# A fused network on one core: the attention layer's moments by aggregates, its keys and queries normalised on ScalarE

### What does this kernel compute?

```python
def _L1_attn_ref(input_sequence, Wk, bk, gk, betak, Wq, bq, gq, betaq, Wv, bv, gv, betav):
    EPS = 1e-05
    def _proj_ln(x, W, b, g, beta):
        y = jnp.einsum('blc,cd->bld', x, W) + b
        mu = jnp.mean(y, axis=-1, keepdims=True)
        var = jnp.var(y, axis=-1, keepdims=True)
        return (y - mu) * jax.lax.rsqrt(var + EPS) * g + beta
    values = _proj_ln(input_sequence, Wv, bv, gv, betav)
    k = _proj_ln(input_sequence, Wk, bk, gk, betak)
    q = _proj_ln(input_sequence, Wq, bq, gq, betaq)
    scores = jnp.einsum('blc,bLc->blL', k, q)
    attn = jax.nn.softmax(scores, axis=-1)
    out = jnp.einsum('blL,bLc->blc', attn, values)
    return out + input_sequence

x = x + 0.5 * _L1_ffn_ref(_layernorm(x), ...)   # attention of 16 heads, then one of 4 experts for each token
x = x + _L1_attn_ref(_layernorm(x), ...)        # the layer of the change
x = x + 0.5 * _L1_ffn_ref(_layernorm(x), ...)
```

### What was edited?

The seven small VectorE operations that put together mean and variance of twelve rows become twelve `bn_aggr`. GpSimd adds the epsilon and works out the offset, minus mean times reciprocal deviation. ScalarE normalises keys and queries (eight tiles of 128x128 a pass) with scale and offset; VectorE keeps the four tiles of the values. The slot numbers stay as they are. The transposes of keys and queries wait for ScalarE's semaphore.

```diff
@@ GpSimd
                     if (p := due("a_rawrs", g)) is not None:
                         pool.wait_ge(V.var12, p + 1)
+                        pool.tensor_tensor(ve12[:, :], mv12[:, :, 1], epsilon12[:, :], ALU.add).then_inc(V.ve12, 1)
+                        pool.tensor_tensor(minus12[:, :], mv12[:, :, 0], negative12[:, :], ALU.mult)
+                        pool.wait_ge(V.ve12, p + 1)
                         pool.tensor_tensor(rs12[:, :], ve12[:, :], half12[:, :], ALU.pow).then_inc(V.rstd12, 1)
+                        pool.wait_ge(V.rstd12, 2 * p + 1)
+                        pool.tensor_tensor(off12[:, :], minus12[:, :], rs12[:, :], ALU.mult).then_inc(V.rstd12, 1)
@@ ScalarE, after a_exp and before a_kc in the slot
+                    for t in range(TP):
+                        if (p := due(f"a_norm{t}", g)) is not None:
+                            act.wait_ge(V.rstd12, 2 * p + 2)
+                            for k in range(2):
+                                u = 3 * t + k
+                                last = act.activation(RAW[:, t, k, :], RAW[:, t, k, :], ACT.Identity,
+                                                      scale=rs12[:, u:u + 1], bias=off12[:, u:u + 1])
+                            last.then_inc(V.normkq, 1)
@@ TensorE
                             at = AT_BANK[f"a_kT{h}", p]
-                            pe.wait_ge(V.norm12, 4 * p + 4)
+                            pe.wait_ge(V.normkq, 4 * p + 4)
                             turn(room(at), RAW[:, :, h, :], V.kqT)
@@ VectorE
-                            dve.wait_ge(V.rstd12, p + 1)
-                            for k in range(3):
-                                u = 3 * t + k
-                                last = dve.tensor_scalar(RAW[:, t, k, :], RAW[:, t, k, :], mean12[:, u:u + 1],
-                                                         rs12[:, u:u + 1], ALU.subtract, ALU.mult)
-                            last.then_inc(V.norm12, 1)
+                            dve.wait_ge(V.rstd12, 2 * p + 1)
+                            u = 3 * t + 2
+                            dve.tensor_scalar(RAW[:, t, 2, :], RAW[:, t, 2, :], mv12[:, u, 0:1], rs12[:, u:u + 1],
+                                              ALU.subtract, ALU.mult).then_inc(V.norm12, 1)
                     if (p := due("a_rawst", g)) is not None:
-                        link = Link(dve, V.link_b, p, 6, TP)
-                        dve.wait_ge(V.link_b, 6 * p + TP)
-                        dve.tensor_tensor(dif12[:, :], st12[:, :, 1], st12[:, :, 4], ALU.subtract)
-                        dve.tensor_tensor(mean12[:, :], st12[:, :, 1], st12[:, :, 4], ALU.add)
-                        link(dve.tensor_tensor(var12[:, :], st12[:, :, 2], st12[:, :, 5], ALU.add))
-                        dve.tensor_tensor(dif12[:, :], dif12[:, :], dif12[:, :], ALU.mult)
-                        dve.tensor_scalar(mean12[:, :], mean12[:, :], 0.5, None, ALU.mult)
-                        link(dve.tensor_scalar(var12[:, :], var12[:, :], 1.0 / P, LN_EPS, ALU.mult, ALU.add))
-                        dve.scalar_tensor_tensor(out=ve12[:, :], in0=dif12[:, :], scalar=0.25, in1=var12[:, :],
-                                                 op0=ALU.mult, op1=ALU.add).then_inc(V.var12, 1)
-                        link.close()
+                        dve.wait_ge(V.link_b, TP * p + TP)
+                        for u in range(12):
+                            last = dve.bn_aggr(mv12[:, u, :], st12[:, u, :])
+                        last.then_inc(V.var12, 1)
```

More of the change, by code:

```diff
@@ L517, in program @@
         gains = sb("gains", [P, 6])
-        dif12, mean12, var12 = (sb(f"{k}12", [P, 12]) for k in ("dif", "mean", "var"))
+        mv12 = sb("mv12", [P, 12, 2])
+        epsilon12, negative12, minus12, off12 = (sb(f"{k}12", [P, 12]) for k in ("epsilon", "negative", "minus", "off"))
         ve12 = sb("ve12", [P, 12])
@@ L669, in program @@
             var12 = sem("attn_var12")
+            ve12 = sem("attn_ve12")
+            normkq = sem("attn_normkq")
             rstd12 = sem("attn_rstd12")
@@ L1070, in _ @@
             pool.memset(half12[:, :], -0.5).then_inc(consts_done, 1)
+            pool.memset(negative12[:, :], -1.0).then_inc(consts_done, 1)
+            pool.memset(epsilon12[:, :], LN_EPS).then_inc(consts_done, 1)
             pool.memset(half[:, :], -0.5).then_inc(consts_done, 1)
@@ L1075, in _ @@
             pool.memset(STM[:, :, :], 0.0).then_inc(consts_done, 1)
-            pool.wait_ge(consts_done, 6)
+            pool.wait_ge(consts_done, 8)
             run_phases(pool, {"ffn": ffn, "linear": linear}, layers())
@@ L1339, in layers @@
                 return slot
-            act.wait_ge(consts_done, 6)
+            act.wait_ge(consts_done, 8)
             act.activation(spare[:, :], half[:, :], ACT.Identity)
```

### What did one profiled run look like?

The page is one execution under the profiler, slowest core; times in us unless marked ns, Lnnn a source line. Parts: engine busy times, 40 slices in busy tenths (PEclk is TensorE's granted clock), DMA queues, the critical chain, the costliest instruction groups (busy, mean ns, idle before and its releaser), DMA issues.

```text
span 1300.0 us, 29810 instructions
## 1 busy us (share of the span) xinstructions
PE 1079.8 (83%) x10496; PEld 704.9 (54%) x10496; DVE 936.3 (72%) x3057; ACT 810.6 (62%) x1818; POOL 653.2 (50%) x679
## 2 busy tenths in 40 slices
PE   3799999998545777989999999999999998997772
PEld 3566666666411232645656556565565664564561
DVE  5468778866455657678998999999999877772321
ACT  3666656644511555777767777677787787777441
POOL 5334444445740124265665756657566465444543
PEclk8699989998655876999999999999999999999776
DMA  8100000000032223343443433434333344322333
GB/s 268 34 2 2 2 2 2 3 2 1 13 107 79 75 76 104 108 153 110 130 126 112 135 114 115 127 114 134 114 114 126 120 151 130 124 86 93 100 99 88
DMA packets 116338, 116.70 MB, mean 90 GB/s; under 512 B 9288, under 2 KB 100040, under 8 KB 116040
## 3 DMA queue, kind: packets, MB, share of 16 engines
q1 hardware_dynamic: 103336, 76.41, 19.0%
q0 software_dynamic: 11008, 36.81, 8.8%
q10 hardware_dynamic: 1848, 1.57, 0.4%
HBM read 73.01 MB, written 42.15 MB: 89 GB/s over the span
## 4 chain that ended last, share of the span: by engine, by line
PE 54%; DVE 20%; issue 8%; POOL 6%; ACT 6%; DMA 4%; SPq 1%; ACTq 0%; POOLq 0%; DVEq 0%
PE bank L1694 7%; PE bank L1633 7%; PE bank L1647 7%; PE bank L1672 7%; DVE NM L2216 5%; PE bank L1452 2%; PE bank L1734 2%; PE bank L1394 1%; PE bank L1464 1%; DVE st L2288 1%; DVE dif L2275 1%; PE bank L1739 1%; POOL rs L1060 1%; PE bank L1775 1%; PE bank L1753 1%
## 5 line engine op out<-in xcount | busy, mean ns | idle before, releaser
L2216 DVE TENSOR_REDUCE NM<-bank 128x2 f32<-128x512 f32 x512 | 342.0, 684 | 102.9 <-PE bank L1700 98.3
L1226 ACT ACTIVATE PBS<-bank 128x512 f32<-128x512 f32 x512 | 297.4, 601 | 138.3 <-PE bank L1694 134.4
L1694 PE MATMUL bank<-QS,KS 50*128 50x256 bf16 x1024 | 198.3, 283 | 69.3 <-DVE NM L2216 47.2
L1700 PE MATMUL bank<-KS,QS 48*128 48x256 bf16 x1024 | 206.3, 293 | 20.4 <-DVE NM L2216 11.4
L889 POOL TENSOR_TENSOR rs<-ve,half 128x4 f32<-128x4 f32 x80 | 82.7, 1034 | 262.2 <-DVE ve L2134 170.8
L1694 PEld LDWEIGHTS bank<-QS,KS 50*128 50x128 bf16 x1024 | 61.5, 95 | 210.9 <-issue 96.2
L1672 PE MATMUL bank<-PBS,V 128*32 128x256 f32 x2048 | 146.3, 406 | 0.2 <-ACT OT L1216 0.2
L992 POOL DMA_INDIRECT scr_x<-XS,POS x64 | 63.8, 997 | 56.1 <-DVE POS L2191 41.4
L1672 PEld LDWEIGHTS bank<-PBS,V 128*32 128x32 f32 x2048 | 55.5, 113 | 53.7 <-issue 24.2
L1208 ACT ACTIVATE HB<-bank,W 128x128 f32<-128x128 f32 x256 | 72.9, 373 | 17.8 <-PE bank L1633 13.8
L1633 PE MATMUL bank<-XT,W 128*128 128x128 f32 x512 | 78.4, 301 | 3.5 <-ACT HB L1208 2.8
(11 more groups left out here) (296 smaller groups left out, 2515.1 us busy)
## 6 DMA issues: line engine op xcount, KB each, us to landing
QS<-scr_q SPq DMA_DIRECT2D x64, 192.0 KB
KS<-scr_k SPq DMA_DIRECT2D x60, 192.0 KB
XD<-scr_x SPq DMA_DIRECT2D x16, 448.0 KB
scr_q<-PQ SPq DMA_DIRECT2D x32, 192.0 KB, 2.0
scr_k<-PQ SPq DMA_DIRECT2D x30, 192.0 KB, 2.1
scr_q<-PQ SPq DMA_DIRECT2D x32, 128.0 KB, 1.9
scr_y<-YB SPq DMA_DIRECT2D x16, 256.0 KB, 2.3
scr_k<-PQ SPq DMA_DIRECT2D x30, 128.0 KB, 1.9
```

What stands on the lines that cost most here:

```text
L1226: act.activation(PB[i % PB_SLOTS][:, :, :], bank[1 + i % 2][:, :].rearrange("p (k t) -> p k t", k=2), ACT.Exp).then_inc(A.e, 1)
L1694: last_s = pe.matmul(bank[1 + s % 2][:, k * T:(k + 1) * T], KS[(n - 1) % 2][r, b, s // 2, k * P:(k + 1) * P], QS[(n - 1) % 2][r, b, s // 2 ...
L1700: last_m = pe.matmul(bank[3 + s % 2][:, k * T:(k + 1) * T], QS[n % 2][r, b, h + k, qt * P:(qt + 1) * P], KS[n % 2][r, b, h + k, :], start= ...
L2216: dve.tensor_reduce(NM[:, 2 * b + qt, h:h + 3:2], bank[3 + i % 2][:, :].rearrange("p (u t) -> p u t", u=2), AX_X, ALU.max, negate=True).th ...
```

### What were the times without the change?

| | |
|---|---|
| median of three executions | 1297.63 us |
| the profiled execution, its own time | 1301.87 us |
| its span in the trace | 1300.0 us |
| TensorE matmul busy | 1079.8 us (83%) |
| VectorE busy | 936.3 us (72%) |
| ScalarE busy | 810.6 us (62%) |
| GpSimd busy | 653.2 us (50%) |
| chain that ended last | PE 54%, DVE 20%, issue 8%, POOL 6%, ACT 6% |

### Did it help?

Slower: a run takes 0.83% more time than it did.

Four executions of the changed kernel took 1312.57 us (median, 1308.52 to 1313.54), beside 1300.47 us for the kernel before in the same comparison: a ratio of 1.0083, 95% interval 1.0042 to 1.0124. It became slower by 0.8%, and lies above the predicted range. The kernel before itself is 2.8 us longer here than the 1297.63 us that the prediction started from. In the page after, VectorE's busy time falls by 18.5 us and ScalarE's rises by 20.0 us; ScalarE's share of the chain that ended last rises from 6% to 9%, VectorE's falls from 20% to 13%.

A forecast was written before the change was run, and what follows sets the result against it. TensorE was taken to bound, VectorE right behind. Per pass, 1.9 us less waiting for VectorE against 1.3 us more for exponentials nets 0.6 us, 5 us in all: 1293 us, range 1277 to 1309.

The forecast's parts named there:

- The first part: In the attention passes TensorE bounds, busy 51.16 of 54 us, with VectorE right behind it at 50.36 us.
- The relief from the eight normalisations: Eight of twelve normalisations leave VectorE at 0.27 us each, 2.1 us a pass.
- The stall in the moments: Seven small VectorE operations take 2.9 us, the first waiting for GpSimd; twelve aggregates take 1.1 us, saving 1.8 us.
- forecast to fall by 31 us: VectorE's busy time loses 3.9 us a pass, 31 us in eight passes.
- What of the relief reaches the end: Of TensorE's 2.2 us a pass of waits for VectorE, 1.9 us close behind the moments go.
- the price of the burst: On ScalarE's queue 3.5 us of activations precede the exponential and `zn0`; some 1.3 us a pass return as TensorE's wait.
- The sum: Net gain over the attention passes of 0.6 us a pass, 5 us in all, to 1293 us.
- The way to a slower kernel that the prediction also gave: Two banks absorb almost nothing, TensorE waits 3 us a pass for exponentials: 1306 us, over 1315 without VectorE's gain.

### Why was the prediction wrong?

**The main cause.** The change gives ScalarE eight activations of a tile each in one piece of 3.2 us, in every one of eight passes, ahead of an exponential and of an expert's relu for which TensorE has soon to wait. With keys and queries left on VectorE and only the aggregates changed, the kernel took 1296.63 us, a ratio of 0.996 to the kernel before; with the move to ScalarE alone, 1316.42 us, a ratio of 1.0105. In that last kernel TensorE's waits for VectorE's maxima stayed as they were (20.7 us from 610 to 1060 us, before 20.6), waits of 9.1 us for the second expert's relu were new, 1.3 us in a pass, and a pass took 1.4 us longer. With none, four and eight activations on ScalarE beside the aggregates, a pass at full clock took 52.7, 52.8 and 54.35 us (before: 53.6 us). The second four cost 1.5 us a pass, more than the 0.87 us that the aggregates bring.

**What bounds the kernel.** The prediction said that TensorE bounds, with VectorE right behind it, at 51 and 50 of 54 us busy, and gave ScalarE 41 of 54 us, with little room just where the eight activations land. The first part held in part: the aggregates' relief on VectorE did come out as time, 0.87 us a pass. The relief from the eight normalisations did not: with the move alone, TensorE's waits for VectorE stayed. ScalarE's 76% was an average over the pass; where the burst stands the results behind it were needed soon, and TensorE waited 2.1 us for them in a pass.

**The stall in the moments.** It was predicted that twelve aggregates would not wait for GpSimd's product as the first small operation did (2.14 us), and would take 1.1 us instead of 2.9. That step was right: they took 0.90 us while GpSimd multiplied. The Trainium skill, "SBUF — State Buffer", section "SBUF: two separate sides", says that VectorE and GpSimd share one pair of ports under an exclusive lock, taken by a VectorE operation with two SBUF inputs or in a two-port mode. By that rule a difference of two SBUF tiles should stand behind a GpSimd product, and the trace agrees with its 2.14 us. Not foreseen was that part of the relief comes back: one of the normalising operations that stay on VectorE now takes 1.19 us instead of 0.34, as GpSimd's next product runs beside it, and of the four custom VectorE operations in a pass that write `Z` from `XS` and `R` two take some 1.35 us instead of one, beside GpSimd's products, where the usual time is 0.29. VectorE's busy time was forecast to fall by 31 us and fell by 18.5.

**What of the relief reaches the end.** Predicted were 1.9 us less of TensorE's waits for VectorE in a pass, those close behind the moments. This term was too large: only two of the three waits stand there, 0.73 and 0.81 us, and the third, 0.7 us, stands some 16 us ahead of the power and stayed. The waits fell by 1.5 us (from 2.2 to 0.7) in the full change. With the aggregates alone they fell by 0.8 us, because a new one of 0.75 us follows the twelve normalisations, which all stay on VectorE there; as time, the aggregates were worth 0.87 us a pass.

**The step that failed: the price of the burst.** The prediction said that "some 1.3 us of the burst should come back as a wait" for exponentials, the work behind it on ScalarE for which TensorE can run two banks ahead. TensorE waited 2.05 us instead, and mostly for something else. As time, the moved normalisations cost 1.66 us a pass net of the relief that they gave VectorE (54.35 against 52.69). The path was only half named: two score banks stand between TensorE and the exponential, and that wait is 0.7 us; the larger one, 1.4 us, is for the second expert's relu, which sits behind the burst in the queue and which the prediction left out. The sum therefore had the wrong sign: forecast was 0.6 us less a pass, measured 0.8 us more, 6.3 us over eight passes. The way to a slower kernel that the prediction also gave, banks that absorb almost nothing and 1.1 us more a pass, at 1306 us, has the sign and nearly the size right, but not the wait: it put 3 us on the exponentials, which came to 0.7 us.

**The rest of the difference.** The medians differ by 12.1 us, and the longer passes at full clock account for 6.3. The granted clock is a second term: in the two profiled executions the missing clock between 610 and 1060 us, length times one less the granted clock, is 8.6 us after and 3.5 us before. From the first pass's power to the eighth's the changed kernel took 384.4 us and the kernel before 376.8, 7.6 us more: seven times 0.8 us is 5.5, and the other 2 us lie in the passes in which the clock fell, two after and one before. These two executions are 6.6 us apart as wholes (1308.52 and 1301.87). With the activations spread over three slots, and the transposes of keys and queries left at their place, TensorE waited 2.4 us in each pass, the missing clock was 27.3 us and the kernel took 1333.92 us. So a long wait of TensorE has a second price in clock. But six of the eight passes of the changed kernel kept the full clock behind their waits, the clock fell in the kernel before too, and no run held it constant: how much of the other 6 us between the medians is clock, and how much the spread of single executions (1291 to 1304 us for the kernel before), stays open.

**Was it the burst or ScalarE's load?** Splitting the eight activations in two, with the transposes of keys and queries a slot later, took 1312.23 us, and the later transposes alone 1322.29 us; a pass took 54.9 and 55.55 us. The length of a piece counts at equal load. It is not the whole price: the kernel with two pieces is still slower than the one before by a ratio of 1.0085, of which the later transposes have a part (1.2 us a pass, measured with the burst in one piece). That ScalarE's work can be placed in this pass at no cost is not shown; with eight activations no kernel beat the one before.

### What carries over to other kernels?

Before work goes to an engine with a low busy share, look at the slots where it lands: what stands behind it in that queue, and for how long the consumer can go on without it. Price a small dose first; here four tiles cost 0.12 us a pass (1294.95 us in all) and the next four 1.5 us. And a change with two halves is to be measured in halves: the aggregates alone gained 0.4%, and the move alone lost 1%.

### What did the runs show of the hardware?

With the eight activations spread over three slots, TensorE waited 2.4 us in each of eight passes, behind a shorter wait of 0.3 us, and close to the end of that wait the granted clock fell to 0.50, that is 1.2 instead of 2.4 GHz, for some 7 us: a score matmul took 0.39 instead of 0.28 us, and eight expert matmuls 2.08 instead of 1.16 us. In the changed kernel, with waits of 0.66 and 1.39 us close together, it fell about them in two of eight passes. The Trainium skill, "TensorE: Matmul & The Clock Gate", section "HAM oscillation — how this bites in real kernels", describes a clock that falls again and again when TensorE stands for its data in every iteration; the kernel with the spread activations shows the same with a ScalarE result as what is waited for.

The contention of VectorE and GpSimd was not the same for every GpSimd operation. Beside a product of two tiles a normalising operation took 1.19 us instead of 0.34, and ended 0.08 us after the product. Beside a power the same operation was not held up: in the kernel before, GpSimd's power on 4 elements a partition ran from 680.76 to 681.84, and the twelve normalisations that began at 680.68 took 0.34 us each, started 0.26 us apart:

```profile
680.68 3.18 DVE L2269 TENSOR_SCALAR RAW<-RAW,mean,rs 128x128 f32<-128x128 f32 x12
...
680.76 1.08 POOL L889 TENSOR_TENSOR rs<-ve,half 128x4 f32<-128x4 f32 x1
```

The power took 2.31 us for 12 elements a partition and 1.03 us for 4 in the changed kernel, 0.16 us for each element more. A product of 12 elements took 0.20 us.
